# Own rows gathered with the edges, bias rows added by matmuls, another tile order, and both value rows of a duo summed on TensorE

### What does this kernel compute?

```python
# layers 0, 2 and 3
qkv = (layer_norm(x, g1, be1) @ w_qkv).reshape(n, 3, 8, 32)
q, k, v = qkv[:, 0], qkv[:, 1], qkv[:, 2]
scores = jnp.einsum('nhd,mhd->hnm', q, k) * SCALE
attn = jax.nn.softmax(jnp.where((adj != 0)[None], scores, -jnp.inf), axis=-1)
out = jnp.einsum('hnm,mhd->nhd', attn, v).reshape(n, 256)
x = x + out @ w_proj + b_proj
h2 = layer_norm(x, g2, be2)
x = x + jax.nn.gelu(h2 @ w1 + b1) @ w2 + b2
# layer 1
h = x @ Wt.T + bt
s = leaky_relu(h @ Wa.T + ba, 0.2)
w = jax.nn.softmax(jnp.where(adj > 0, s, NEG), axis=1)
y = x + (w @ h) @ Wp.T + bp
x = gamma * (y - mean(y)) * rsqrt(var(y) + EPS) + beta
```

### What does the change do?

- Each node's own row is now one gathered row of four parts (key, value, query, `x`) and takes a duo of its own in the ring; its neighbours follow in duos, and the node itself is taken out of its list. The separate table and the separate fetch of `x` and query are gone. In the third attention layer, key, value and query of the own row come by plain transfers on SyncE's queue. The slots of the tiles become 231 neighbour slots and 26 own ones (256 slots before); the duos of a layer become 147 (135 before), 37 of them of one row (14 before).
- The list phase has one more MATCH_REPLACE a tile, a load of the diagonal, a few steps after the sort that move the tiles to their new order, and two loads of the sorted lists in place of 26.
- `b_proj` and `b2` are split in three bfloat16 parts and added by a matmul with rows of ones into the PSUM bank; GpSimd's additions are gone. VectorE waits for the weights at the head of a layer to make the parts.
- The tiles come in another order: medium ones first, the fullest in the middle. The ring has 22 duos in place of 18.
- TensorE takes both weighted value rows of a duo, in two matmuls; VectorE's addition of the two is gone.
- ScalarE copies `x` out of the own row, and `x` with `h` is staged in a buffer before it is stored.

The diff, cut to its core:

```diff
-SLOTS = (24, 15, 14, 13, 12, 12, 11, 11, 11, 10, 10, 10, 9, 9, 9, 9, 8, 8, 8, 7, 7, 7, 6, 6, 5, 5)
-RING = 18
+SLOTS = (24, 14, 13, 12, 11, 11, 10, 10, 10, 9, 9, 9, 8, 8, 8, 8, 7, 7, 7, 6, 6, 6, 5, 5, 4, 4)
+PAIR_ORDER = (12, 11, 10, 9, 8, 7, 0, 6, 5, 4, 3, 2, 1)
+RING = 22
...
-    block_at = [t // 2 if t % 2 == 0 else T - 1 - t // 2 for t in range(T)]
+    block_at = [b for k in PAIR_ORDER for b in (T - 1 - k, k)]
     slots = [SLOTS[b] for b in block_at]
-    duos = [-(-c // 2) for c in slots]
+    duos = [1 + -(-c // 2) for c in slots]
...
             sync.wait_ge(S["o1_free"], uses.no("o1", phase, stage, g))
-            sync.dma_start(kv_d[table][t * P:(t + 1) * P, :], kv_st[:, i, :]).then_inc(S[f"kv_stored_{i}"], 16)
-            sync.dma_start(xq_d[t * P:(t + 1) * P, :], xq[:, t, :]).then_inc(S["xq_stored"], 16)
+            sync.dma_start(rows_d[table][t * P:(t + 1) * P, 0:3 * D], kv_st[:, i, :]).then_inc(S[f"kv_stored_{i}"], 16)
+            sync.dma_start(rows_d[table][t * P:(t + 1) * P, 3 * D:], x[:, t, :]).then_inc(S["xq_stored"], 16)
...
+                    dve.match_replace(out=cand[:, 1, :], in_to_replace=self_no[:, t, :], in_values=cand[:, 0, :], imm_value=0.0).then_inc(
+                        vec.sem, vec.one())
...
+        def width(t, j):
+            return 1 if j == 0 else min(2, slots[t] - 2 * (j - 1))
...
# layer_pe
-                        pe.matmul(ps_a[:, 0:D], identf[:], ring[:, k % RING, 0, D:2 * D], start=(j == 0),
-                                  stop=(j == duos[t] - 1)).then_inc(S["spread"], 1)
+                        for i in range(width(t, j)):
+                            m = pe.matmul(ps_a[:, 0:D], identf[:], ring[:, k % RING, i, D:2 * D], start=(j == 0),
+                                          stop=(j == duos[t] - 1 and i == width(t, j) - 1))
+                        m.then_inc(S["spread"], 1)
...
+                            pe.matmul(ps_w[:, 0, :], ones_3[:], bias_3[:, 0, :], start=True, stop=False)
...
+                                pe.matmul(ps_o[:, 1, :], ones_3[:], bias_3[:, 1, :], start=True, stop=False)
...
# layer_act
+                                if L < 2:
+                                    own_landed(act, t)
+                                    act.activation(x[:, t, :], own_duo(t)[:, 3 * D:4 * D], ACT.Copy).then_inc(S["x_copied"], 1)
                                 weigh(t)
...
# layer_dve
-                        last = dve.tensor_tensor(v, v, w.unsqueeze(3).to_broadcast([P, n, HEADS, HD]), ALU.mult)
+                        dve.tensor_tensor(v, v, w.unsqueeze(3).to_broadcast([P, n, HEADS, HD]), ALU.mult).then_inc(S["spreadable"], 1)
...
-                        if n == 2:
-                            last.then_inc(vec.sem, vec.one())
-                            m = vec.n
-                            bg.advance()
-                            dve.wait_ge(vec.sem, m)
-                            of = ring[:, k % RING, :, D:2 * D]
-                            last = dve.tensor_tensor(of[:, 0, :], of[:, 0, :], of[:, 1, :], ALU.add)
-                        last.then_inc(S["spreadable"], 1)
...
+                    weights_landed(dve)
+                    dve.tensor_copy(bias_hi[:], rows[:]).then_inc(vec.sem, vec.one())
...
# layer_pool
+                        if j == 0 and L == 2:
+                            return
+                        ring_free(pool, t, j)
+                        if j == 0:
+                            if t >= 4:
+                                pool.wait_ge(S["product"], U0 + first_duo[t - 4] + 1)
+                            pool.indirect_dma_start(own_duo(t), None, rows_d[table], bass.IndirectOffsetOnAxis(
+                                ap=ids[:, t:t + 1], axis=0)).then_inc(S[f"own_landed_{t % 4}"], 16)
+                            return
...
-                    def fetch_node(t):
...
-                            pool.tensor_tensor(xb[:, b], xp, row(0), ALU.add).then_inc(S["xb"], 1)
...
-                            pool.tensor_tensor(xb[:, b], xp, row(1), ALU.add).then_inc(S["xb2"], 1)
```

More of the change, by code:

```diff
@@ L99, in graph_layers @@
     GW = 3 * GH + 1
-    kv_d = [nc.dram_tensor(f"kv_rows_{i}", [NP, 2 * D], F32).ap() for i in range(2)]
+    rows_d = [nc.dram_tensor(f"node_rows_{i}", [NP, 4 * D], F32).ap() for i in range(2)]
+    halves_d = [r.rearrange("n (a c) -> (n a) c", a=2) for r in rows_d]
+    own_d = nc.dram_tensor("own_rows_by_place", [NP, 3 * D], F32).ap()
+    q_d = nc.dram_tensor("queries_by_place", [NP, D], F32).ap()
     adjT_d = nc.dram_tensor("adj_transposed", [T, P, NP], F8).ap()
@@ L378, in graph_layers @@
             NG = len(GROUPS)
-            N_CONST = 13 + sum(c < NB for c in slots)
+            N_CONST = 16 + sum(c < NB for c in slots)
             plan = schedule("first", [(2 * g + o, stage, g) for g in range(PAIRS) for o, stage in
@@ L392, in first_sync @@
                 load_adjacency(2)
+                every = adj_d.rearrange("a b -> (a b)")[0:NP * NP:NP + 1]
+                with nc.allow_non_contiguous_dma(reason="one number per node, once"):
+                    sync.dma_start(diag_i[:], every.rearrange("(t p) -> p t", p=P)).then_inc(S["diagonal"], 16)
                 for t in range(T + 4):
@@ L401, in first_sync @@
                 sync.wait_ge(S["scattered"], 16 * T)
[L402 to L405, removed]
+                sync.dma_start(rec_at[:, 0:PAIRS, :], lists_d[0:PAIRS * P, :].rearrange("(t p) c -> p t c", p=P)).then_inc(S["reloaded_0"], 16)
+                sync.wait_ge(S["reloaded_0"], 16)
+                sync.wait_ge(S["reloaded_1"], 16)
+                sync.wait_ge(S["diagonal"], 16)
                 sync.wait_ge(S["xq_stored"], 16 * T)
@@ L560, in lists_by_place @@
+                    dve.tensor_scalar(nbr_row[:], list_f[:], 2.0, None, ALU.mult)
                     dve.tensor_copy(ids[:], rec_at[:, :, 0])
-                    dve.tensor_scalar(no_edge[:], rec_at[:, :, 1:REC], 0.0, MASKED, ALU.is_equal, ALU.mult)
-                    dve.tensor_tensor(over[:, :, 1:REC], rec_at[:, :, 1:REC], beyond[:], ALU.mult).then_inc(vec.sem, vec.one())
+                    dve.tensor_scalar(ids_2[:], rec_at[:, :, 0], 2.0, None, ALU.mult)
+                    dve.tensor_scalar(no_edge[:], rec_at[:, :, 1:], 0.0, MASKED, ALU.is_equal, ALU.mult)
@@ L563, in lists_by_place @@
+                    dve.tensor_tensor(over[:, :, 1:REC], rec_at[:, :, 2:], beyond[:], ALU.mult).then_inc(vec.sem, vec.one())
                     dve.wait_ge(vec.sem, vec.n)
@@ L826, in graph_layers @@
                 gather_at.setdefault(at, []).append((t, j))
-        width = lambda t, j: min(2, slots[t] - 2 * j)
+        first_slot = lambda j: 0 if j == 0 else 2 * j - 1
+        def width(t, j):
+            return 1 if j == 0 else min(2, slots[t] - 2 * (j - 1))
         landed_count, total = {}, [0] * RING
         for t in range(T):
-            for j in range(duos[t]):
+            for j in range(1, duos[t]):
                 r = (first_duo[t] + j) % RING
@@ L870, in transformer_layer, with own_landed, own_duo, ring_free @@
                 END = max(plan) + 1
-                def landed(engine, t, j):
-                    r = (first_duo[t] + j) % RING
-                    engine.wait_ge(s_ring[r], L * total[r] + landed_count[t, j])
+                def own_landed(engine, t):
+                    r = t % 4
+                    if L < 2:
+                        engine.wait_ge(S[f"own_landed_{r}"], 16 * (L * (T // 4 + (r < T % 4)) + t // 4 + 1))
+                    else:
+                        engine.wait_ge(S[f"own_loaded_{r}"], 16 * (t // 4 + 1))
+                def landed(engine, t, j):
+                    if j == 0:
+                        own_landed(engine, t)
+                    else:
+                        r = (first_duo[t] + j) % RING
+                        engine.wait_ge(s_ring[r], L * total[r] + landed_count[t, j])
+                def own_duo(t):
+                    return ring[:, first_duo[t] % RING, :, :].rearrange("p a c -> p (a c)")
+                def ring_free(engine, t, j):
+                    k = first_duo[t] + j
+                    if k >= RING:
+                        engine.wait_ge(S["spread"], U0 + k - RING + 1)
+                        if L < 2:
+                            earlier_tiles = sum(first_duo[u] <= k - RING for u in range(T))
+                            engine.wait_ge(S["x_copied"], T0 + earlier_tiles)
                 def x2_ready(engine, g):
@@ L885, in layer_sync, with load_own @@
                 def layer_sync(sync):
-                    landed(sync, 0, AHEAD - 1)
+                    def load_own(t):
+                        ring_free(sync, t, 0)
+                        if t >= 4:
+                            sync.wait_ge(S["product"], U0 + first_duo[t - 4] + 1)
+                        sync.dma_start(own_duo(t)[:, 0:3 * D], own_d[t * P:(t + 1) * P, :]).then_inc(S[f"own_loaded_{t % 4}"], 16)
+                    if L == 2:
+                        for t, j in gather_at[-1]:
```

(24 more changed lines are left out.)

210 lines of the change are left out of this document (132 added, 78 removed).

### Where does the old version spend its time?

One profiled execution on the slowest core, in us unless ns is written; L12 is line 12 of the kernel. 1 busy time (PEld: TensorE's weight loads), 2 busy tenths in 40 slices (PEclk: granted clock), 3 DMA queues, 4 the chain that ended last, 5 costly groups with the idle time before them and its releaser, 6 DMA issues. The chain is left out here.

```text
span 2242.1 us, 22575 instructions
## 1 busy us (share of the span) xinstructions
PE 1466.2 (65%) x7000; PEld 1091.7 (49%) x7000; DVE 1562.1 (70%) x3592; ACT 685.1 (31%) x1171; POOL 1343.1 (60%) x1320
## 2 busy tenths in 40 slices
PE   3656653015788777739961588887886167887786
PEld 2333332004566566637730366665664045665565
DVE  6999996157778978327635787877750497878881
ACT  6555551002233233212320224334332012332331
POOL 7444443466777787104447777777721676777751
PEclk9666666556899999869985689999998578898998
DMA  8555531285556555044438655556510764555530
GB/s 322 197 199 193 195 146 62 58 246 154 160 164 180 163 172 153 9 145 135 169 129 251 181 149 160 173 161 174 165 34 27 221 179 135 165 169 149 168 111 15
DMA packets 115354, 344.06 MB, mean 153 GB/s; under 512 B 23088, under 2 KB 34064, under 8 KB 111888
## 3 DMA queue, kind: packets, MB, share of 16 engines
q0 software_dynamic: 71008, 229.83, 35.3%
q1 hardware_dynamic: 40672, 109.16, 13.8%
q10 hardware_dynamic: 3536, 3.41, 0.5%
HBM read 289.18 MB, written 53.15 MB: 153 GB/s over the span
## 5 line engine op out<-in xcount | busy, mean ns | idle before, releaser
L1188 POOL DMA_INDIRECT gathered_edges<-kv_rows,neighbour_rows x768 | 766.1, 998 | 250.0 <-issue 218.1
L929 PE MATMUL ps_a<-gathered_edges,identity_f 128*128 128x256 f32 x810 | 307.0, 484 | 485.3 <-DVE gathered_edges L1100 467.1
L929 PEld LDWEIGHTS ps_a<-gathered_edges,identity_f 128*128 128x128 f32 x810 | 159.1, 225 | 583.9 <-DVE gathered_edges L1100 567.5
L1053 DVE TENSOR_TENSOR query_times_key<-gathered_edges,x_and_queries 128x512 f32<-128x512 f32 (+1 forms) x405 | 265.7, 660 | 141.2 <-DMA gathered_edges<-kv_rows,neighbour_rows 140.1
L961 PE MATMUL ps_w<-ff_input_transposed,w_and_w 128*128 128x256 f32 x1248 | 313.8, 409 | 5.8 <-ACT ff_input_transposed L278 5.7
L296 PE MATMUL ps_o<-w_qkv,qkv_input_transposed 128*128 128x512 f32 (+1 forms) x624 | 281.9, 597 | 21.8 <-issue 20.5
L971 PE MATMUL ps_o<-w_and_w,ff_hidden 128*128 128x256 f32 x1248 | 293.6, 388 | 1.8 <-ACT kv_to_store L320 1.7
L961 PEld LDWEIGHTS ps_w<-ff_input_transposed,w_and_w 128*128 128x128 f32 x1248 | 257.5, 209 | 53.6 <-ACT ff_input_transposed L278 13.9
L1091 DVE TENSOR_TENSOR gathered_edges<-gathered_edges,ps_q 128x512 f32<-128x512 f32 (+1 forms) x405 | 262.4, 648 | 4.5 <-ACT ps_q L1001 3.2
L971 PEld LDWEIGHTS ps_o<-w_and_w,ff_hidden 128*128 128x128 f32 x1248 | 242.4, 195 | 37.8 <-issue 3.3
L1059 DVE TENSOR_REDUCE edge_scores<-query_times_key 128x16 f32<-128x512 f32 (+1 forms) x405 | 258.8, 643 | 2.0
(11 more groups left out here) (145 smaller groups left out, 2042.5 us busy)
## 6 DMA issues: line engine op xcount, KB each, us to landing
adj_rows<-adj_in SPq DMA_DIRECT2D x26, 1664.0 KB, 7.4
kv_rows<-kv_to_store SPq DMA_DIRECT2D x52, 256.0 KB, 2.1
x_and_query_rows<-x_and_queries SPq DMA_DIRECT2D x52, 256.0 KB, 2.4
gathered_edges<-kv_rows,neighbour_rows POOLq DMA_INDIRECT x768, 3.7
adj_transposed_in<-adj_transposed SPq DMA_DIRECT2D x26, 416.0 KB, 3.3
w_and_w<-L_w SPq DMA_DIRECT2D x6, 1024.0 KB, 13.8
adj_transposed<-adj_transposed_tile SPq DMA_DIRECT2D x13, 416.0 KB, 5.1
adj_transposed<-x_plus_bias SPq DMA_DIRECT2D x13, 416.0 KB, 5.1
```

Source lines behind the costliest of these rows:

```text
L929: pe.matmul(ps_a[:, 0:D], identf[:], ring[:, k % RING, 0, D:2 * D], start=(j == 0), stop=(j == duos[t] - 1)).then_inc(S["spread"], 1)
L1053: dve.tensor_tensor(prod[:, k % 2, 0:n, :], ring[:, k % RING, 0:n, 0:D], q, ALU.mult).then_inc(S["product"], 1)
L1188: pool.indirect_dma_start(ring[:, k % RING, i, :], None, kv_d[table], bass.IndirectOffsetOnAxis(ap=nbr_row[:, t, c:c + 1], axis=0)).then_i ...
```

### How fast was the old version?

| | |
|---|---|
| median time of 3 runs | 2242.3 us (2237.75 to 2244.86) |
| the profiled execution: its time, its span | 2243.88 us, 2242.1 us |
| mean granted TensorE clock | 0.814 |
| TensorE (PE) busy | 1466.2 us, 65% |
| VectorE (DVE) busy | 1562.1 us, 70% |
| ScalarE (ACT) busy | 685.1 us, 31% |
| GpSimd (POOL) busy | 1343.1 us, 60% |
| moved by DMA | 344.06 MB, 153 GB/s |

### What happened to the run time?

The edit saved 3.5% of the run time.

| | before | after |
|---|---|---|
| median of 4 runs | 2240.98 us (2237.75 to 2244.86) | 2161.64 us (2155.71 to 2171.16) |
| the profiled execution's span | 2242.1 us | 2154.0 us |
| mean granted TensorE clock | 0.814 | 0.861 |

The ratio is 0.9649, with a 95% interval of 0.9611 to 0.9688: the kernel became 79 us faster. The profiled execution after was the fastest of its four, so the two spans lie 88 us apart.

What follows compares the result with a forecast made beforehand. GpSimd was taken to set the pace in the attention layers, with TensorE the next limit. 2242 - 150 (GpSimd's relief) - 30 (tile order) + 15 (list phase) + 15 (weights wait) = 2092 us, range 2025 to 2160.

Steps and rivals of the forecast that it cites:

- One gather costs 1.28 us of GpSimd, and at this pace GpSimd sets the time of the kernel before: Attention layers before: a gather takes 0.998 us plus 0.284 us issue, and GpSimd's instructions fill its time.
- 66 us a layer taken off GpSimd, of which 50 would be kept, 150 us in all: Each attention layer: 25 gathers (32 us) and 26 bias additions (34 us) leave GpSimd; 50 us a layer saved.
- TensorE becomes the limit: Attention layers: TensorE, already 84 us busy in 100, becomes the second layer's limit and nearly that of the others.
- The price forecast for an added matmul, 0.45 us: TensorE, attention layers: an extra spreading matmul, ready behind another, costs 0.45 us, together 55 us a layer.
- VectorE's wait for the weights at the head of a layer, about 5 us: Head of each attention layer: VectorE waits for the weights, a loss of about 5 us a layer.
- Medium tiles first, some 10 us a layer: Start of each attention layer: medium tiles instead of the 24-slot one bring TensorE in earlier, some 10 us saved.
- The list phase, 15 us slower: List phase, VectorE busy: one more replacement in 26 tiles and more steps behind the sort cost about 15 us.
- own rows with 12 added duos a layer: VectorE, attention layers: splitting into one own row and pairs adds 12 duos, some 6 us.
- bias rows added by matmuls: TensorE, attention layers: the bias matmuls were put at 5 us a layer.
- The strongest way to a slower time: TensorE, 84% busy: 366 added matmuls at 0.97 us, 355 us, hold up ring and gathers, giving 2300 us; slower: 0.05.

### Why was the prediction wrong?

The main cause of the gain is that GpSimd's queue was relieved and no longer ties GpSimd and VectorE together: 26 additions and 25 gathers a layer left it, and with the additions went the waits of each engine for the other. With the additions and gathers put back on GpSimd, unread, the changed kernel went from 2161.6 to 2198.2 us; with the waits around the additions put back too, to 2248.4 us, beside 2246.3 us of the kernel before. So GpSimd's load is worth 32 us and the waits 50 us, and the two together, 82 us by the ratios, are as large as the whole measured gain of 79 us. Around them stand a gain and a loss that nearly cancel: order and ring bring 25 us, and the new wait for the weights costs 32 us.

Three limits of this. The waits were put back in both directions at once: VectorE's idle time grew by 57 us, and GpSimd's before its additions from 9.4 to 104.2 us; which of the two costs more stays open. In that kernel GpSimd also waits for the end of its own additions (36.0 us before the next gather, 4.2 without), so 50 us may be too much. And with the load back VectorE's key multiplications take 309.2 us where they took 270.0, so some of the 32 us may be longer instructions on VectorE and not a longer queue.

The higher granted clock, 0.861 for 0.814, isn't the cause: with the load and the waits back it was 0.848, and in the kernel before with both value rows summed on TensorE 0.841, and neither was faster than the kernel before.

The prediction said 2092 us with a range up to 2160; measured were 2161.6 us. Point by point:

- **One gather costs 1.28 us of GpSimd, and at this pace GpSimd sets the time of the kernel before: half right.** In the stretch of 100 us that the prediction read (1400 to 1500 us), GpSimd waited for another engine for 3.0 us only. But over 1300 to 1700 us it waited for some 62 us of 400, nearly all for VectorE, and with the same load put back the changed kernel took 2198 us and not 2246. GpSimd's queue held the kernel before by its load and its waits together. The kernel before with both value rows of a duo summed on TensorE, 154 us off VectorE's busy time, took 2257.0 beside 2246.3 us, and VectorE's wait for GpSimd's bias addition grew from 92.9 to 177.2 us. That fits, but TensorE was given 121 matmuls a layer in that run, so it isn't proof.
- **66 us a layer taken off GpSimd, of which 50 would be kept, 150 us in all: the step that failed.** Put back, this work cost 32 us, 11 a layer. With the waits, which weren't in the sum, GpSimd's relief brought 82 us, 27 a layer. The 66 us were priced nearly as if the next engine had room for them. TensorE's busy time in 100 us rose from 84 to 96 in the second layer, and VectorE and TensorE then hold each other: in the changed kernel VectorE waits for TensorE 136.2 us before the addition of the projected tile and 90.7 us before it takes the sum of a tile, and TensorE waits 288.6 us for weighted value rows. With the second value row of each duo left out of the sum the kernel took 2093 us, so 330 matmuls are worth 75 us. That the two engines take turns in being late is read from these waits and these times; no run shows it by itself.
- **TensorE becomes the limit: half right.** The price forecast for an added matmul, 0.45 us, is 0.23 us of time by that run, so 122 a layer come to some 28 us, an estimate, and not 55. But TensorE is not alone: with the addition back on VectorE and the matmuls gone the kernel took 2164.5 us, the same as with them. The same work costs the same on either engine, and summing both value rows on TensorE brought nothing that can be measured.
- **The waits between VectorE and GpSimd weren't in the sum.** They brought the larger part of the gain, up to 50 us, and stood in the trace of before with 92.9 us of VectorE's and 92.4 us of GpSimd's time. The forecast took only busy and issue time from GpSimd. As the total was too high anyway, this omission hid part of the error in the step above: without this unforeseen gain the time would have lain up to 50 us further off, and that it came is luck.
- **VectorE's wait for the weights at the head of a layer, about 5 us: too small.** VectorE stands idle for 39 us at the head of each layer, 116 us in all. With the bias parts made after the first tile the kernel took 2134.1 us, ratio 0.9508 beside 0.9649, so the wait costs 32 us, 11 a layer; 15 us were forecast for the three.
- **Medium tiles first, some 10 us a layer: the head was right, the time too large.** With the old order in the changed kernel the first matmuls came 29 us later in sum, but the time was only 14 us longer. With the ring of 18 as well, on top of GpSimd's old load and waits, it was 25 us.
- **The list phase, 15 us slower: wrong.** It took 429.0 us, where it took 433.5. The added replacement and the longer sort cost half of the forecast: the scatter of the lists ended at 414.9 us, where it ended at 407.5. But two loads of the sorted lists take the place of 26, and VectorE had them 5.7 us after the scatter, not 14.9; the forecast left that out. From there to the first gather it was 2.6 us less.

The sum with the measured terms, in us: -82 for GpSimd's load and waits, -25 for order and ring, +32 for the weights, -4.5 for the list phase, together -79.5. The first two terms were measured one on top of the other, and the kernel with all of them put back stood 28 us above the kernel before; the last two, measured elsewhere, come to 27.5. Differences of this kind are uncertain by 6 to 12 us, so that they meet within 1 us is luck. It leaves about nothing for the parts that weren't tried alone: own rows with 12 added duos a layer, and bias rows added by matmuls, for which 5 us a layer were forecast. How much of the 25 us is the ring's wasn't tried either.

The strongest way to a slower time, 366 added matmuls at 0.97 us each, 355 us in all, didn't come: the group's busy time rose by 128 us, 0.35 us for each added matmul. The mean record of the group fell from 484 to 423 ns, with a granted clock of 0.95 to 1.00 in the full stretches, where it was 0.88 to 0.93.

### What carries over to other kernels?

When the busiest queue is relieved, don't price the relief at its own busy time: here 66 us a layer were worth 11. Ask which pair of engines waits for each other behind it, and test by removing work from each of the two. An operation that another engine waits for costs its place in the queue, not its length: a 1.28 us addition behind gathers held VectorE for up to 10.5 us, and such waits are read from the view of waits, not from shares of busy time. A wait can change its partner and stay: look at the whole idle time before an instruction. A wait for weights at the head of a stage is worth moving to where the data is first needed: here it brought 32 us, though GpSimd's gathers could run ahead.

### What did the runs show of the hardware?

GpSimd's additions lengthen some of VectorE's instructions. With 78 of them put back, read by nobody, the mean key multiplication went from 616 to 702 ns, and the slowest took 2391 ns; both of its inputs are in SBUF. The reduction with one input stayed at 611 and 609 ns, and the weighting of the values, one input of which is in PSUM, at 604 and 602 ns. VectorE's addition of the two value rows, both in SBUF, took 494 ns in the kernel before and 423 ns in the changed kernel with that addition put back; this fits, though more than GpSimd's additions differs between the two. The Trainium skill, page "SBUF — State Buffer", section "SBUF: two separate sides", says that a VectorE operation with two SBUF inputs and a GpSimd operation that reads SBUF take an exclusive lock on a shared pair of ports, so that the later one waits for the whole of the other; the three means agree with that.

A gather's busy time isn't the transfer: 1004 ns busy beside a median of 3.8 us from issue to landing in the changed kernel. The Trainium skill, page "Perfetto Trace Analysis", section "DMA Instruction — SWDGE (GPSIMD)", says that the window ends when the descriptors are generated; the two numbers agree.
